# Softmax attention: products of a head on its own 32 rows, and the last weighted sum in the next slot

## What was changed

The score products and the products by keys contract over the 32 rows of the head (24 of them for the scores) and read the stacks themselves: `qs` and `ks` for the scores, `kk` and `qn` by keys, where `kk` is a plain copy of `ks`. ScalarE writes one copy of q instead of four masked ones, GpSimd one of k. The mask matmuls are functions of their own; where a slot scores ahead, its turn is now the score product or products, the product by keys, the mask by keys, the masks of the scores. The weighted sum of the last tile of keys, and ScalarE's read of the sums, stand in the next slot, after the products of its second unit; only the last slot of a block keeps them at its end. Some steps of a slot have other places. The table of the heads' rows is no longer loaded. In the experts, the transposing of the soft weights and what follows it stand earlier for the steps that are not the shared one.

```diff
-    STACK_AT, SCORE_STEPS, NEG_AT, OUT_AT = [7, 12], 12, 14, 3
+    STACK_AT, SCORE_STEPS, NEG_AT, OUT_AT, LAST_AT = [8, 10], 12, 14, 5, 1
     STACK_FIRST = [4, 11]
     ROOT_AT, NORM_AT = 5, 9
-    READ_Q_AT = [7, 8, 9, 10]
-    READ_K_AT, NORMALISE_AT = 15, 6
+    READ_Q_AT = 9
+    READ_K_AT, NORMALISE_AT = 14, 8
...
-        ks, qn = sb("k_stack", [P, 2, S], F32R), sb("q_stack_neg", [P, 2, S], F32R)
-        qz, kz = sb("q_stack_one", [P, 2, HG, S], F32R), sb("k_stack_one", [P, 2, HG, S], F32R)
-        own = sb("own_rows", [P, 2, HG])
+        ks, kk, qs, qn = [sb(n, [P, 2, S], F32R) for n in ("k_stack", "k_stack_copy", "q_stack", "q_stack_neg")]
...
-                nc.tensor.matmul(s_ps[u % NSB][:, 0:N], qz[:, par, h, qi * P:(qi + 1) * P],
-                                 ks[:, par, 0:N], start=True, stop=False, skip_group_check=True)
-                nc.tensor.matmul(s_ps[u % NSB][:, qi * P:N], identb[:, :], maskb[:, 0, :], start=False, stop=True,
+                rows = slice(h * 32, h * 32 + 3 * BD)
+                nc.tensor.matmul(s_ps[u % NSB][:, 0:N], qs[rows, par, qi * P:(qi + 1) * P],
+                                 ks[rows, par, 0:N], start=True, stop=False, skip_group_check=True)
+
+            def mask_score(u):
+                qi = UNITS[u][0]
+                nc.tensor.matmul(s_ps[u % NSB][:, qi * P:(qi + 1) * P], identb[:, :], maskb[:, 0, :], start=False, stop=True,
                                  skip_group_check=True).then_inc(scored, 1)
...
-                    pe.wait_ge(k_masked, G + 1)
+                    pe.wait_ge(k_copied, G + 1)
...
+                rows = slice(h * 32, (h + 1) * 32)
+                nc.tensor.matmul(bank[:, 0:N], kk[rows, par, kj * P:(kj + 1) * P], qn[rows, par, kj * P:S],
                                  start=True, stop=False, skip_group_check=True)
-                nc.tensor.matmul(bank[:, 0:P], identb[:, :], maskb[:, 1, :], start=False, stop=True,
+
+            def mask_keys(u):
+                nc.tensor.matmul(p_ps[u % NPB][:, 0:P], identb[:, :], maskb[:, 1, :], start=False, stop=True,
                                  skip_group_check=True).then_inc(by_keys, 1)
...
-                    keys(b, g, par, u)
+                    ahead = range(-(-NU * u // SCORE_STEPS), min(NU, -(-NU * (u + 1) // SCORE_STEPS)))
+                    if last or not ahead:
+                        keys(b, g, par, u)
+                        mask_keys(u)
+                    if not last and ahead:
+                        for a in ahead:
+                            score(b, g + 1, 1 - par, a)
+                        keys(b, g, par, u)
+                        mask_keys(u)
+                        for a in ahead:
+                            mask_score(a)
+                    if u == LAST_AT and not first:
+                        weigh(b, g - 1, 1 - par, BT - 1)
                     if u == OUT_AT and not first:
                         out_tokens(b, g - 1)
-                    if not last:
-                        for a in range(-(-NU * u // SCORE_STEPS), min(NU, -(-NU * (u + 1) // SCORE_STEPS))):
-                            score(b, g + 1, 1 - par, a)
                     if not last and not at(g, NHG - 2) and u in STACK_AT:
                         stack(b, g + 2, par, STACK_AT.index(u))
                     if u % HG == HG - 1 and u > HG:
@@ -1913,7 +1920,8 @@
                         neg(b, g + 1, 1 - par)
                     if u == NORM_AT and norm:
                         ln_tensor(nc, c, pe, ln, b + 1, s_ps)
-                weigh(b, g, par, BT - 1)
+                if last:
+                    weigh(b, g, par, BT - 1)
...
-                for h in range(HG):
-                    last = nc.gpsimd.tensor_scalar(kz[:, par, h, :], ks[:, par, :].bitcast(F32), own[:, 1, h:h + 1],
-                                                   None, ALU.mult)
-                last.then_inc(k_masked, 1)
+                nc.gpsimd.tensor_copy(kk[:, par, :], ks[:, par, :].bitcast(F32)).then_inc(k_copied, 1)
...
-            def read_q(b, g, par, h):
-
-                if h == 0:
-                    act.wait_ge(stack_ps, 2 * (b * NHG + g) + 1)
-                last = nc.scalar.activation(qz[:, par, h, :], t_ps[:, :], ACT.Copy, scale=own[:, 0, h:h + 1])
-                if h == HG - 1:
-                    last.then_inc(q_stacked, 1)
+            def read_q(b, g, par):
+
+                G = b * NHG + g
+                act.wait_ge(stack_ps, 2 * G + 1)
+                nc.scalar.activation(qs[:, par, :], t_ps[:, :], ACT.Copy).then_inc(q_stacked, 1)
...
-                    if kj >= 2 and h == 0:
+                    if h == 0 and (kj >= 2 or not at(g, 0)):
                         act.wait_ge(weighted, BT * G + kj - 1)
                     nc.scalar.activation(ex[:, kj % 2, h, 0:S - kj * P], p_ps[u % NPB][:, 0:S - kj * P], ACT.Exp)\
                         .then_inc(exped, 1)
-                    if u in READ_Q_AT and not last and not at(g, NHG - 2):
-                        read_q(b, g + 2, par, READ_Q_AT.index(u))
+                    if u == LAST_AT + 1 and not at(g, 0):
+                        read_out(b, g - 1)
+                    if u == READ_Q_AT and not last and not at(g, NHG - 2):
+                        read_q(b, g + 2, par)
                     if u == NEG_AT and not last:
                         read_neg(b, g + 1, 1 - par)
                     if u == ROOT_AT and norm:
                         ln_scalar_root(nc, c, act, ln, b + 1)
                     if u == NORM_AT + 1 and norm:
                         ln_scalar_read(nc, c, act, ln, b + 1, s_ps)
-                read_out(b, g)
+                if last:
+                    read_out(b, g)
```

In the experts (the same move stands in `soft_low` and `read_soft_T` of the other engines):

```diff
+                if third:
+                    transpose_soft(s - 2)
                 if shared:
                     down(s, 0)
-                    if third:
-                        transpose_soft(s - 2)
                     main(s, 2)
                     if second:
                         scalar_rows(s - 1)
```

More of the change, by code:

```diff
@@ L1483, in _ @@
                     normalise(b + 2)
-                if shared and third:
+                if third:
                     soft_low(s - 2)
                 hidden(s, 2)
-                if not shared and third:
-                    soft_low(s - 2)
                 if s < NB or not is_pair(s + 1):
@@ L1621, in _ @@
                     read_scalar_T(s - 1)
-                if not shared and third:
-                    read_soft_T(s - 2)
                 hidden_high(s, 2)
@@ L1726, in softmax_attention @@
             "high", "stacked", "stack_psum", "q_stacked", "k_stacked")]
-        k_masked = sem("k_masked")
+        k_copied = sem("k_copied")
         scored, maxed, halved_hi, halved = sem("scored"), sem("maxed"), sem("max_high"), sem("max_halves")
@@ L1793, in _ @@
             sp.dma_start(sin[:, :, :, :].rearrange("p t a d -> p (t a d)"), c.dram["b_sin"]).then_inc(loaded, 16)
-            sp.dma_start(own[:, :, :].rearrange("p s h -> p (s h)"), c.dram["b_own"]).then_inc(loaded, 16)
             sp.dma_start(maskf[:, :, :].rearrange("p a n -> p (a n)"), c.dram["b_mask"]).then_inc(loaded, 16)
@@ L1866, in keys @@
                     pe.wait_ge(exped, G * NU + u - NPB + 1)
-                nc.tensor.matmul(bank[:, 0:N], kz[:, par, h, kj * P:(kj + 1) * P], qn[:, par, kj * P:S],
+                rows = slice(h * 32, (h + 1) * 32)
+                nc.tensor.matmul(bank[:, 0:N], kk[rows, par, kj * P:(kj + 1) * P], qn[rows, par, kj * P:S],
                                  start=True, stop=False, skip_group_check=True)
-                nc.tensor.matmul(bank[:, 0:P], identb[:, :], maskb[:, 1, :], start=False, stop=True,
+            def mask_keys(u):
+                nc.tensor.matmul(p_ps[u % NPB][:, 0:P], identb[:, :], maskb[:, 1, :], start=False, stop=True,
                                  skip_group_check=True).then_inc(by_keys, 1)
@@ L1983, in body @@
                     score(b, 0, 0, u)
+                    mask_score(u)
                     if u in STACK_FIRST:
@@ L2004, in _, with copy_k @@
         def _(pool):
-            def own_k(b, g, par):
+            def copy_k(b, g, par):
                 G = b * NHG + g
@@ L2034, in body @@
                 if first:
-                    pool.wait_ge(loaded, 16 * 5)
+                    pool.wait_ge(loaded, 16 * 4)
                     pool.wait_ge(out_loaded, 32)
@@ L2048, in body @@
                 split(nc.gpsimd, pool, b, 1, 1)
-                own_k(b, 0, 0)
+                copy_k(b, 0, 0)
                 pool.wait_ge(vread, 2 * b + 2)
@@ L2055, in body @@
                         split(nc.gpsimd, pool, b, 2 * t + p + 2, p)
-                        own_k(b, 2 * t + p + 1, 1 - p)
+                        copy_k(b, 2 * t + p + 1, 1 - p)
                         place_v(b, 2 * t + p + 2, p)
-                own_k(b, NHG - 1, 1)
+                copy_k(b, NHG - 1, 1)
             blocks(pool, lambda: None, body, lambda: None)
@@ L2156, in first @@
```

(11 more changed lines are left out.)

## The program it belongs to

```python
dh = C // H                     # 256 // 32 = 8
q = split_heads(hidden_states @ Wq.T + bq)
k = split_heads(hidden_states @ Wk.T + bk)
v = split_heads(hidden_states @ Wv.T + bv)
...
scores = jnp.einsum('bhqd,bhkd->bhqk', q, k) / math.sqrt(dh)
scores = jnp.where(causal[None, None], scores, -jnp.inf)
weights = jax.nn.softmax(scores, axis=-1)
out = jnp.einsum('bhqk,bhkd->bhqd', weights, v)
out = out.transpose(0, 2, 1, 3).reshape(B, T, H * dh)
return out @ Wo.T + bo
```

## Where the time went without the edit

| what | value |
|---|---|
| median of 3 runs | 2184.26 us (2182.4 to 2187.19) |
| profiled execution, its own time | 2187.42 us |
| span of its trace | 2185.6 us |
| mean granted TensorE clock | 0.961 |
| busy TensorE / VectorE / ScalarE / GpSimd | 1989.2 / 1281.5 / 935.4 / 492.1 us |

### Its profile

The page is one execution under the profiler, slowest core; times in us unless marked ns, Lnnn a source line. Parts: engine busy times, 40 slices in busy tenths (PEclk is TensorE's granted clock), DMA queues, the critical chain, the costliest instruction groups (busy, mean ns, idle before and its releaser), DMA issues. The chain is left out here.

```text
span 2185.6 us, 32028 instructions
## 1 busy us (share of the span) xinstructions
PE 1989.2 (91%) x11344; PEld 1470.8 (67%) x11344; DVE 1281.5 (59%) x2598; ACT 935.4 (43%) x1613; POOL 492.1 (23%) x520
## 2 busy tenths in 40 slices
PE   5999999999798999999879899799799898999998
PEld 3666666666476788888656556465555776888887
DVE  4666666666575555565455556455555774555554
ACT  2333333333264433343247456366366654333332
POOL 1222222222000001000156345354444000110010
PEclk9999999999999999999979989889799998999999
DMA  9300000000215231311100000000000143223111
GB/s 347 96 1 1 1 0 0 0 1 0 97 33 148 71 93 46 98 46 45 61 1 0 1 1 1 1 1 1 1 1 1 52 124 93 66 78 94 45 51 52
DMA packets 55624, 101.08 MB, mean 46 GB/s; under 512 B 10824, under 2 KB 27336, under 8 KB 55112
## 3 DMA queue, kind: packets, MB, share of 16 engines
q1 hardware_dynamic: 55496, 99.36, 15.6%
HBM read 83.16 MB, written 24.04 MB: 49 GB/s over the span
## 5 line engine op out<-in xcount | busy, mean ns | idle before, releaser
L2078 DVE TENSOR_REDUCE b_neg_max<-b_ps_scores 128x1 f32<-128x384 f32 (+3 forms) x512 | 231.0, 486 | 174.7 <-PE b_ps_scores L1833 170.9
L2220 ACT ACTIVATE b_exp<-b_ps_by_keys 128x256 f32<-128x256 f32 (+3 forms) x512 | 215.8, 441 | 110.1 <-PE b_ps_by_keys L1869 103.8
L1640 POOL CAST f_low_rank_stack<-f_soft_stack 64x1024 fp32r<-64x1024 f32 x64 | 70.9, 1107 | 819.3 <-PE f_ps_up L1116 680.4
L1867 PE MATMUL b_ps_by_keys<-b_q_stack_neg,b_k_stack_one 128*128 128x256 f32 (+3 forms) x512 | 204.8, 414 | 13.3 <-ACT b_exp L2220 8.5
L536 POOL TENSOR_TENSOR a_roped<-a_roped,a_rope_sin 128x512 f32<-128x512 f32 x80 | 123.8, 1547 | 413.5 <-DVE a_rope_sin L435 413.5
L1831 PE MATMUL b_ps_scores<-b_k_stack,b_q_stack_one 128*128 128x384 f32 (+3 forms) x512 | 202.2, 432 | 8.3 <-ACT b_q_stack_one L2197 8.3
L2013 POOL TENSOR_SCALAR b_k_stack_one<-b_k_stack,b_own_rows 128x512 fp32r<-128x512 f32 x128 | 198.4, 1567 | 0.5 <-PE b_ps_by_keys L1869 0.3
L1507 ACT ACTIVATE f_hidden_high<-f_gated 128x512 fp32r<-128x512 f32 (+1 forms) x120 | 75.8, 632 | 263.0 <-PE f_ps_down_low L1141 139.3
L1507 ACT ACTIVATE f_low_rank_stack<-xT 64x1024 fp32r<-64x1024 f32 x128 | 135.0, 1055 | 54.1 <-DVE xT L1333 52.5
L307 PE MATMUL a_ps_proj<-xT,a_w_qkv 128*128 128x512 f32 x320 | 152.5, 600 | 5.5 <-DVE a_rope_sin L435 5.4
L1867 PEld LDWEIGHTS b_ps_by_keys<-b_q_stack_neg,b_k_stack_one 128*128 128x128 f32 x512 | 105.2, 207 | 70.5 <-issue 37.0
(11 more groups left out here) (250 smaller groups left out, 4882.1 us busy)
## 6 DMA issues: line engine op xcount, KB each, us to landing
f_scalar_rows<-scalars SPq DMA_DIRECT2D x64, 256.0 KB
soft_rows<-f_softT SPq DMA_DIRECT2D x8, 1024.0 KB, 7.1
f_soft_rows<-soft_rows SPq DMA_DIRECT2D x32, 256.0 KB, 3.2
f_scalar_rows<-scalars SPq DMA_DIRECT2D x64, 96.0 KB, 2.5
w_copy<-in_w1p SPq DMA_DIRECT2D x1, 4800.0 KB, 26.5
e_first_layer<-in_w SPq DMA_DIRECT2D x1, 3840.0 KB, 38.8
f_w_low<-w_copy SPq DMA_DIRECT2D x4, 960.0 KB
w_low<-w_copy SPq DMA_DIRECT2D x4, 960.0 KB
```

The lines of the kernel that those rows point to most:

```text
L1867: nc.tensor.matmul(bank[:, 0:N], kz[:, par, h, kj * P:(kj + 1) * P], qn[:, par, kj * P:S], start=True, stop=False, skip_group_check=True)
L2078: nc.vector.reduce_max(nmax[:, qi, h:h + 1], s_ps[u % NSB][:, 0:(qi + 1) * P], AX, negate=True)\
L2220: nc.scalar.activation(ex[:, kj % 2, h, 0:S - kj * P], p_ps[u % NPB][:, 0:S - kj * P], ACT.Exp)\
```

## Timing with the edit

The kernel now needs 11.9% more time.

The changed kernel takes 2443.7 us (median of 4 runs, 2440.7 to 2444.2) against 2183.3 us before: 1.119 times as long, 95% interval 1.116 to 1.122. The forecast was 2110 us.

What follows compares the result with a forecast made beforehand. It took TensorE's queue to bound the softmax attention stage; 2.4 us off each of 28 slots (67 us) and 2.1 us at each of four block starts made 75 us, so 2110 us, between 2075 and 2160.

Steps and rivals of the forecast that it cites:

- TensorE's queue set the pace: Softmax attention stage, 597 us with TensorE busy for 529: inside a block nothing else runs that long; a slot takes 14.31 us.
- The rival: Attention stage: clock drops from 0.91 to 0.75 of full speed, costing about 110 us against 75, 2220 us; chance 0.05.
- a gain of 75: Softmax attention: 67 us from 28 slots that also score ahead, plus 2.1 us at each of four block starts.
- The gain that was forecast: Each of 28 attention slots that also score ahead: 2.4 us less, from 1.2, 0.7 and 0.5 us.
- The largest term: Attention slots: score and key product side by side on different 32-row parts, each turn losing about the shorter; 1.2 us a slot.
- some 11 turns in a slot: Attention slot: turns whose score and key product run side by side, a 320-column product being 0.13 us.
- The moved weighted sum and the q copies: Attention slots: later last weighted sum fills holes, 0.7 us; one q copy instead of four on ScalarE, 0.5 us on TensorE's queue.
- the block starts: Four attention block starts, where the q copies hold back the first scores: 2.1 us saved at each.

## Review

### Why the prediction was wrong

**The main cause: the clock.** The prediction had TensorE's queue set the pace (right) and priced its work at 2.4 GHz (wrong). Products on 24 or 32 of 128 rows let the granted clock fall to 1.2 GHz and stay there: 0.54 over the attention stage, which went from 621 to 887 us. With the products of the changed kernel put back on 128 rows, with the masked copies that they need and the rest of the change kept, it took 2165.5 us at a stage clock of 0.92. With the narrow products alone put into the kernel before, it took 2712.7 us, at a stage clock of 0.53. A slot of the changed kernel takes 23.02 us at 1.2 GHz. At 2.4 GHz it would take about 14.0 us, an estimate from a kernel with added matmuls of zeros on all 128 rows (18.27 us a slot, less 4.27 us of added columns). Over 32 slots the difference is 289 us, more than the whole loss of 260.

**The step that failed: what the clock would do.** The prediction had a low clock only as a rival with a chance of 0.05: a quarter-filled array with more holes "lets it drop to 0.75", for 110 us, against a gain of 75. The rival had the cause right in its first half. Its second half, the holes, was not needed, and its size was too small. A stream of 32-row matmuls without a single gap ran at 0.50, a stream of 128-row ones at 1.00, and filling the stage with useless full-height matmuls made it 96 us faster. In steady work the clock was at one of two levels. With filling only before the masks by keys it went between 1.00 and 0.50; with the key products back on 128 rows it was at 0.50 in 19 of 20 steady slots. So 0.75 as an estimate for a whole stage had no row behind it.

The Trainium skill, page "TensorE: Matmul & The Clock Gate", Part 1, says that the gate follows how busy the array has been and names idle gaps as what brings it down. Low clocks at block starts, where TensorE has gaps, agree with it (0.50 before the change, in a window busy for 7.95 of 10 us). The gap-free stretch at 5.00 of 5.00 us busy and 0.50 does not fit it, and the measurement decides: how many of the array's rows the work uses matters as well.

**The gain that was forecast is not there at the full clock either.** The prediction took 2.4 us off 14.3 us for a slot; the estimate of 14.0 us leaves at most 0.3. The largest term was 1.2 us for a score and a key product side by side. In most turns they do run side by side, but at 2.4 GHz that gains nothing. The timeline of the changed kernel with its products on 128 rows, two products of 384 columns and the mask:

```profile
1340.86 0.42 PE L1825 MATMUL b_ps_scores<-b_k_stack,b_q_stack_one 128*128 128x384 f32 x1
1341.12 0.34 PE L1864 MATMUL b_ps_by_keys<-b_q_stack_neg,b_k_stack_one 128*128 128x384 f32 x1
1341.30 0.23 PE L1868 MATMUL b_ps_by_keys<-b_masks,b_ident_bf 128*128 128x128 bf16 x1
```

The same two products on parts of the array, at the full clock in the changed kernel with zeros before every mask, and the matmul on 128 rows that follows; then, in the same kernel, a mask, the product after it, and the product that opens the next turn:

```profile
1346.88 0.44 PE L1824 MATMUL b_ps_scores<-b_k_stack,b_q_stack 24*128 24x384 f32 x1
1346.89 0.43 PE L1866 MATMUL b_ps_by_keys<-b_q_stack_neg,b_k_stack_copy 32*128 32x384 f32 x1
...
1347.25 0.34 PE L1871 MATMUL b_ps_by_keys<-b_zeros_bf,b_ident_bf 128*128 128x384 bf16 x1
```

```profile
1343.43 0.22 PE L1831 MATMUL b_ps_scores<-b_masks,b_ident_bf 128*128 128x128 bf16 x1
...
1343.58 0.38 PE L1824 MATMUL b_ps_scores<-b_k_stack,b_q_stack 24*128 24x256 f32 x1
...
1344.44 0.38 PE L1824 MATMUL b_ps_scores<-b_k_stack,b_q_stack 24*128 24x256 f32 x1
```

On 128 rows, one after the other, the pair holds the queue for 0.44 us (1340.86 to 1341.30); side by side for 0.37 us, of which one product's 384 columns are 0.16. And the product behind a mask starts 0.15 us after it, of which 128 columns are 0.05. Each turn goes from parts to the whole array and back, because the masks use all 128 rows, and the waiting at these two changes eats the overlap. The whole turn from 1343.58 to 1344.44 takes 0.86 us, of which 640 columns of zeros are 0.27, so about 0.59 without them. Before the change the same turn, a product of 384 and one of 256 columns with their masks, took 0.55 us:

```profile
1343.56 0.42 PE L1867 MATMUL b_ps_by_keys<-b_q_stack_neg,b_k_stack_one 128*128 128x384 f32 x1
...
1344.11 0.42 PE L1867 MATMUL b_ps_by_keys<-b_q_stack_neg,b_k_stack_one 128*128 128x384 f32 x1
```

The Trainium skill, page "TensorEngine Tiling (Array Packing)", Key Properties, says that a change of tiling mode drains TensorE; the 0.2 us and 0.1 us that are not columns here agree with it, though no run takes the changes away by themselves. Besides, the prediction counted some 11 turns in a slot. In only nine of the twelve do the two products lie on different rows: in the last three both are of the same head and run one after the other.

The zeros also hide waits, so an interval in which TensorE waits for 0.2 us at most makes the cleaner comparison: the last one of a block. It took 12.93 us before the change and 12.61 us in the changed kernel with its products on 128 rows:

```profile
1353.62 0.60 ACT L2203 ACTIVATE b_q_stack_neg<-b_ps_transposed 128x512 fp32r<-128x512 f32 x1 [0.97 <-PE b_ps_transposed L1848]
1366.55 0.60 ACT L2203 ACTIVATE b_q_stack_neg<-b_ps_transposed 128x512 fp32r<-128x512 f32 x1 [0.18 <-PE b_ps_transposed L1848]
```

```profile
1349.22 0.60 ACT L2212 ACTIVATE b_q_stack_neg<-b_ps_transposed 128x512 fp32r<-128x512 f32 x1 [0.96 <-PE b_ps_transposed L1845]
1361.83 0.60 ACT L2212 ACTIVATE b_q_stack_neg<-b_ps_transposed 128x512 fp32r<-128x512 f32 x1 [0.22 <-PE b_ps_transposed L1845]
```

With narrow products at the full clock it would take about 13.3 us: 17.62 less 4.27 with zeros before every mask, 15.44 less 2.13 with zeros before half of them. By this estimate the narrow products cost some 0.7 us a slot even at 2.4 GHz, where the prediction had them save 1.2.

**The moved weighted sum and the q copies: 1.2 us were forecast, almost nothing came.** In the changed kernel with its products on 128 rows, and so with four q copies, the stage was 8 us shorter than before, 0.3 us for each of 32 slots. In its steady slots, 14.3 us long, the hole before the last sum is gone, but TensorE still stands for 0.71 us until VectorE has the maxima, as its timeline shows:

```profile
1348.65 0.53 PE L1845 MATMUL b_ps_transposed<-b_ident_f32r,b_stack_tokens 128*128 128x128 f32 x4 [0.71 <-DVE b_stack_tokens L2099]
```

The kernel before stands there for some 0.7 us in every steady slot too, a wait that the prediction left out, and the new order adds one of 0.2 us for the maxima. What ScalarE's saved copies (593 ns in place of four of 698) are worth alone was not measured, nor what they are worth at the block starts, where the prediction put 2.1 us each.

**Not forecast:** the rest of the kernel gained. Outside the attention the changed kernel was 13.0 us faster than before, and with its products on 128 rows 12.9 us. That the moved steps in the experts are the cause was not tested alone. But all five kernels that have them began their attention at 1070.6 to 1073.2 us, and the three that lack them at 1076.1 to 1080.5.

**How far the numbers add up.** Read straight from the copies of the negated q stack, the seven slot intervals of each block account for 214 of the 266 us that the stage lost; the other 52 us came at the starts and ends of the blocks, which were not followed step by step. The estimate by the clock, 289 us less about 10 for the slots and 13 outside the stage, gives 266, against 260 measured. It takes all 32 slots as steady ones, so it agrees in size and is no proof of its terms.

### What to carry to other kernels

Before narrowing matmuls to a part of TensorE's rows, ask what clock the stage will get: compare the granted clock of a stage that uses few rows with one that uses all, and price the work at 1.2 GHz if only one or two of the four parts run at a time, as here (0.50 in both cases). Zero rows in a masked operand are not waste if they keep the clock at 2.4 GHz: here masked copies on 128 rows gave 2165 us where true 32-row products gave 2444. Parts of the array paid where all four ran side by side in a long stretch (256 matmuls in 17.4 us), not where each pair was followed by a full-height matmul.

### What the runs showed of the hardware that was not expected

- A TensorE that is busy for 100% of a window can be at half clock: 5.00 of 5.00 us busy at 0.50 with 32-row matmuls, and 1.00 with 128-row ones.
- Four 32-row parts in turn bring the clock to 1.00: 92 matmuls of 512 columns in 5 us, against 24 on 128 rows and 14 on one part. The Trainium skill, page "TensorE: Matmul & The Clock Gate", section "Why this matters for your kernels", gives 3.07 times for four such parts and says that a single 32-row matmul takes as long as one of 128 rows; here it was 3.8 times by the counts (92 to 24), and in a stream at its steady clock the single part took about twice as long as 128 rows (49 matmuls in 20 us, against 46 in 10 us).
- Matmuls of zeros against an identity raise the clock: steady slots of the changed kernel ran at 0.50 without them and at 1.00 with one before every mask.
- Two products side by side on parts of the array gained nothing at the full clock, with a full-height matmul before and behind them: a turn took about 0.59 us, against 0.55 us on 128 rows one after the other.
- Useless work can pay: 1,024 added matmuls made the changed kernel 96 us faster; half as many made it 80 us slower.
